# The first loads of an eight-core attention kernel: another order, other semaphores, a second issuing queue

## The chip, the cores and the metric

The kernel runs on the eight cores of one Trainium2 chip. Every core computes two of the sixteen sequences, loads all weights itself, and no core waits for another. The metric is the device time of the slowest core in microseconds. Cores 0 to 3 are one die, cores 4 to 7 the other.

## The reference

`x` is 16 sequences of 256 tokens with 128 features, all in float32. Two blocks follow one another, each between a layer norm of its input and a layer norm of its output, with the input added:

```python
x = x + layernorm(attention(layernorm(x)))     # 16 heads of 8, no mask
x = x + layernorm(six_layers(layernorm(x)))    # 6 x (local attention, feed forward)

# attention(x), cut
xd      = (x @ W_down).reshape(b, t, 16, 8)
keys    = einsum('bthk,hik->bthi', xd, tokeys) * scale
queries = einsum('bthk,hik->bthi', xd, toqueries) * scale
values  = einsum('bthk,hik->bthi', xd, tovalues)
attn    = softmax(einsum('bqhs,bkhs->bhqk', queries, keys))
out     = einsum('bhqk,bkhs->bqhs', attn, values).reshape(b, t, 128)
return out @ W_unify + b_unify
```

The six layers work on windows of 32 tokens with 16 heads of 64, with rotary tables and normed queries and keys; the change does not touch them.

## The kernel before

The program is written out engine by engine, with a semaphore for each hand-over, and has four parts in time. They are called here the head, the attention stage, the deep stage and the end.

In the head, DMAs bring x and the constants from HBM, and two things are prepared. The first is the fold of the weights: TensorE multiplies `w_down` (128x128) with `qk_pad` (128x1024, the per-head query and key matrices spread out by the host) and with `v_block` (128x128), so that later one multiplication goes from x straight to queries, keys and values. This is `a_fold_weights`; ScalarE takes its three results out of PSUM in `a_take_weights`. The second is the layer norm of x, by sequence c = 0, 1: VectorE centres it (`ln_centre`, L1427 to L1429, which waits for `in_x[c]`), ScalarE squares it (`ln_square`, L909), VectorE sums (`ln_variance`, L1435 and L1436), GpSimd raises to the power -0.5 (`ln_power`, L1235), VectorE scales into `a_x` (`a_scale_x`, L1445). For each sequence TensorE then transposes `a_x` with the identity matrix (`a_turn_x`, L396), ScalarE takes the result (`a_take_x`, L923), and TensorE projects it (`a_project`, L414). ScalarE rounds the upper part of queries and keys (`a_upper_parts`, L931, which reads `parts_at`), and VectorE forms the rest (`a_split`, L1455 and L1456, which reads it too).

The attention stage then runs eight items (two sequences by four groups of four heads) in slots: scores, maxima, second scores, exponentials, mixing, and for each sequence a normalisation, `a_unify` with `w_unify` and the bias `b_unify`. The deep stage runs 24 units (six layers, two token tiles, two sequences); its first matmul is the projection of L595.

Queues. SyncE (SP) issues all loads in one order: x of sequence 0, `w_down`, `qk_pad`, `v_block`, x of sequence 1, `w_unify`, `parts`, `b_unify`, `ident`, `mask`, `rope`, `columns`, then the weights of layers 0 and 1. A DMA adds 16 to its semaphore when it has landed. Six of them share `in_first` and three share `in_const`. Who waits for these: the fold, ScalarE ahead of `a_take_weights`, and VectorE ahead of `a_split(0)` for all six of `in_first`; `a_turn_x(0)` and much later VectorE's mask casts for all three of `in_const`.

Each engine works through its list in the order written. VectorE: `ln_centre(0)`, `ln_variance(0)`, `a_scale_x(0)`, the same three for sequence 1, the wait, `a_split(0)`, `a_split(1)`, the slots. ScalarE: a table load, `ln_square(0)`, `ln_square(1)`, the wait, `a_take_weights`, `a_take_x(0)`, `a_upper_parts(0)` and `(1)`, the slots. TensorE: `a_fold_weights`, `a_turn_x(0)`, `a_project(0)`, `a_project_v(0)`, `a_project(1)`, the slots. GpSimd: `ln_power(0)` and `(1)`, then four memsets of areas of the deep stage, which are waited for just ahead of that stage.

Of the kernel before, what the change touches and what calls it, by code (L numbers as in the profile page):

```python
# [16 lines left out]
P = 128  # L17
# [50 lines left out]
def build(nc, x, w_down, qk_pad, v_block, w_unify, b_unify, w_qkv, w_o, scales, w1, w2, columns,  # L68
# [7 lines left out]
    with ctx:  # L76
# [3 lines left out]
        def sem(name):  # L80
            return ctx.enter_context(nc.semaphore(name))
# [36 lines left out]
        with nc.sbuf_tensor("a_qk", [P, SIDES, A_DEEP, TOKENS], f32r) as a_qk:  # L118
# [81 lines left out]

        in_x = [sem(f"in_x{c}") for c in range(SEQS)]
        in_const, in_first, in_cols = sem("in_const"), sem("in_first"), sem("in_cols")
        in_q, in_k, in_v, in_o, in_scales, in_w1, in_w2 = (
            [sem(f"{name}{i}") for i in range(2)]
            for name in ("in_q", "in_k", "in_v", "in_o", "in_scales", "in_w1", "in_w2"))
# [44 lines left out]
        y_eps_done, y_rstd_done, y_scaled = sem("y_eps_done"), sem("y_rstd_done"), sem("y_scaled")  # L250
        out_added, out_stored, mask_ready = sem("out_added"), sem("out_stored"), sem("mask_ready")

        CONST_LOADS, FIRST_LOADS = 3, 6
        HALF_ROWS = P // 2

        LAST_UNITS = range(UNITS - LAYER_UNITS, UNITS)
# [32 lines left out]

        @block.sync  # L290
        def _(sp):
            def load_x(c):

                rows = slice(c * LN_TILES, (c + 1) * LN_TILES)
                sp.dma_start(resid[:, rows, :], x.rearrange("(n p) d -> p n d", p=P)[:, rows, :]).then_inc(in_x[c], 16)

            def load_projections(layer):

                at = layer % 2
                sp.dma_start(scales_sb[:, at, :, :], scales[layer].rearrange("c d -> (c d)").partition_broadcast(P)  # L300
                             .rearrange("p (c d) -> p c d", c=4)).then_inc(in_scales[at], 16)
                for i, done in enumerate((in_q, in_k, in_v)):
                    cols = slice(i * INNER, (i + 1) * INNER)
                    sp.dma_start(w_qkv_sb[:, at, cols], w_qkv[layer, :, cols]).then_inc(done[at], 16)

            def load_rest(layer):

                at = layer % 2
                sp.dma_start(w_o_sb[:, at, :, :], w_o[layer].rearrange("(c p) n -> p c n", p=P)).then_inc(in_o[at], 16)
                sp.dma_start(w1_sb[:, at, :], w1[layer]).then_inc(in_w1[at], 16)  # L310
                sp.dma_start(w2_sb[:, at, :, :], w2[layer].rearrange("(c p) n -> p c n", p=P)).then_inc(in_w2[at], 16)

            load_x(0)
            sp.dma_start(w_down_sb, w_down).then_inc(in_first, 16)
            sp.dma_start(qk_pad_sb, qk_pad).then_inc(in_first, 16)
            sp.dma_start(v_block_sb, v_block).then_inc(in_first, 16)
            load_x(1)
            sp.dma_start(w_unify_sb, w_unify).then_inc(in_first, 16)
            sp.dma_start(parts_at[:, :], parts).then_inc(in_first, 16)
            sp.dma_start(b_unify_sb, b_unify.partition_broadcast(P)).then_inc(in_first, 16)  # L320
            sp.dma_start(ident_f[:, :], ident).then_inc(in_const, 16)
            sp.dma_start(mask_f[:, :], mask).then_inc(in_const, 16)
            sp.dma_start(rope_sb[:, :, :, :], rope).then_inc(in_const, 16)
            sp.dma_start(cols_sb[:, :, :], columns.rearrange("a p n -> p a n")).then_inc(in_cols, 16)
            for layer in range(2):
                load_projections(layer)
                load_rest(layer)

            def spread_band(u):


                layer, tile, seq = place_of(u)
                at = u % 2

                sp.wait_ge(probs_turned, u + 1)
                if u >= 2:
                    sp.wait_ge(mixed, u - 1)
                else:
                    sp.wait_ge(zero_ready, ZEROED)
                for w in range(TILE_WINDOWS):  # L340
                    src = slice(w * WINDOW, (w + 1) * WINDOW)
                    sp.dma_start(band[src, at, w, :], probs_t[src, 1, :]).then_inc(band_ready[at], 16)
                    if w > 0:
                        sp.dma_start(band[(w - 1) * WINDOW:w * WINDOW, at, w, :], probs_t[src, 0, :])\
                          .then_inc(band_ready[at], 16)
                    elif tile > 0:
                        sp.dma_start(band[P - WINDOW:P, at, TILE_WINDOWS, :], probs_t[src, 0, :])\
                          .then_inc(band_ready[at], 16)

            for u in range(UNITS):  # L350
                spread_band(u)
                layer, place = divmod(u + 1, LAYER_UNITS)
                if place == 0 and 2 <= layer + 1 < DEPTH:

                    sp.wait_ge(v_projected, u + 1)
                    sp.wait_ge(table_ready, layer * TILES)
                    load_projections(layer + 1)
                layer, place = divmod(u - 1, LAYER_UNITS)
                if place == 0 and 2 <= layer + 1 < DEPTH:

                    sp.wait_ge(unified, u - 1)
                    sp.wait_ge(ff_down, u - 1)
                    load_rest(layer + 1)
            for u in LAST_UNITS:
                _, tile, seq = place_of(u)

                sp.wait_ge(out_added, u - LAST_UNITS[0] + 1)
                sp.dma_start(out.rearrange("(n p) d -> p n d", p=P)[:, seq * TILES + tile, :],
                             resid[:, seq * TILES + tile, :]).then_inc(out_stored, 16)
            sp.wait_ge(out_stored, LAYER_UNITS * 16)  # L370
# [4 lines left out]
        def _(pe):  # L375
            mm = nc.tensor.matmul

            def a_fold_weights():

                pe.wait_ge(in_first, 16 * FIRST_LOADS)  # L380
                for i in range(2):
                    mm(rest[:, i * CHUNK:(i + 1) * CHUNK], w_down_sb[:, :], qk_pad_sb[:, i * CHUNK:(i + 1) * CHUNK],
                       start=True, stop=True).then_inc(a_w_ps, 1)
                mm(rest[:, 2 * CHUNK:2 * CHUNK + P], w_down_sb[:, :], v_block_sb[:, :], start=True, stop=True)\
                    .then_inc(a_w_ps, 1)

            def a_turn_x(n):
# [3 lines left out]
                if n > 0:  # L391
                    pe.wait_ge(a_v_sb, n)
                else:
                    pe.wait_ge(in_const, 16 * CONST_LOADS)
                for t in range(TILES):
                    last = mm(a_xt_at[:, t * P:(t + 1) * P], a_x[:, t, :], ident_f[:, :], start=True, stop=True,  # L396
                              is_transpose=True)
# [105 lines left out]

            def a_unify(n):

                pe.wait_ge(a_on_sb, n + 1)
                for t in range(TILES):
                    last = mm(a_y_at[:, t * P:(t + 1) * P], a_ot[:, t * P:(t + 1) * P], w_unify_sb[:, :],
# [393 lines left out]
        def _(act):  # L902
            av = nc.scalar.activation

            def ln_square(c):

                act.wait_ge(ln_centred, c + 1)
# [60 lines left out]
            def a_slot(i):  # L968
# [19 lines left out]
                elif i == 8:  # L988
                    square_seq(0, 1)

            nc.scalar.preload_act_table_set("natural_log_exp_and_others")
            for c in range(SEQS):
                ln_square(c)
            act.wait_ge(in_first, 16 * FIRST_LOADS)
            a_take_weights()
            a_take_x(0)
            a_upper_parts(0)
            a_upper_parts(1)
            for i in range(A_ITEMS + 2):
# [1033 lines left out]
```

## Time and profile before

| | us |
|---|---|
| device time, median of three runs | 570.66 |
| the three runs | 569.23, 570.66, 617.37 |
| span of the profiled execution (core 1, the slowest) | 577.2 |
| spans of all cores in it | 561.5 to 577.2 |
| busy on core 1: TensorE, VectorE, ScalarE, GpSimd | 493.9, 438.5, 336.4, 331.7 |

The busy times are sums over the whole span. The head, to which the change belongs, is less than the first twentieth of it, and has to be read from the timeline.

### The profile page before, as it was taken

How to read it: one execution, taken by the hardware profiler on the slowest of the kernel's cores; microseconds unless marked ns; L12 is line 12 of the kernel's file. 1: busy time of each engine (PE TensorE's matmuls, PEld its weight loads, DVE VectorE, ACT ScalarE, POOL GpSimd, SP SyncE). 2: the span in 40 equal slices, each digit the busy share in tenths (PEclk: the TensorE clock that was granted, in tenths of full speed). 3: DMA queues.
4: the chain of work that ended last, by engine and by line, in shares of the span. 5: the costliest groups of instructions: out<-in, count | busy, mean ns of one | idle time of the engine just before them, and what ended most of it. 6: DMA issues, size and time to landing. Idle time of an engine off the chain costs nothing. (4 is left out here: it accounts for less than half of the span.)

```text
span 577.2 us, 12719 instructions; the slowest of 8 cores (561.5 to 577.2 us)
## 1 busy us (share of the span) xinstructions
PE 493.9 (86%) x4630; PEld 343.7 (60%) x4630; DVE 438.5 (76%) x698; ACT 336.4 (58%) x576; POOL 331.7 (57%) x383
## 2 busy tenths in 40 slices
PE   2697676779999999999999999999999999997764
PEld 1454432447677676767766766667666677666653
DVE  3667567996867877966888889888988889887722
ACT  2255433545566567656657676677766777666442
POOL 3500016887566567656667767767677677677211
PEclk9879677997888888888899999999999999998995
DMA  8820000011104113116132071230522301110110
GB/s 142 266 84 1 1 1 0 2 33 33 38 6 151 34 24 85 39 38 119 33 76 70 2 153 36 51 90 6 133 58 57 80 11 38 35 33 0 43 47 5
DMA packets 24860, 31.06 MB, mean 54 GB/s; under 512 B 4704, under 2 KB 15712, under 8 KB 24800
## 3 DMA queue, kind: packets, MB, share of 16 engines
q1 hardware_dynamic: 24800, 30.25, 21.7%
q8 instruction: 38, 0.62, 0.4%
q14 instruction: 22, 0.18, 0.1%
HBM read 18.18 MB, written 0.26 MB: 32 GB/s over the span
## 5 line engine op out<-in xcount | busy, mean ns | idle before, releaser
L1295 POOL TENSOR_TENSOR area<-area 128x1024 f32<-128x1024 f32 x48 | 113.5, 2364 | 51.7 <-DVE area L1665 48.7
L595 PE MATMUL quad<-w_qkv_sb,shifted 128*128 128x512 f32 x192 | 100.5, 652 | 2.2 <-ACT shifted L1013 1.1
L1303 POOL TENSOR_TENSOR area<-area,rnorm 128x1024 f32<-128x1024 f32 x48 | 91.3, 1903 | 3.4
L638 PEld LDWEIGHTS rest<-ident_f,area 128*128 128x128 f32 x384 | 46.5, 146 | 42.8 <-issue 33.1
L638 PE MATMUL rest<-ident_f,area 128*128 128x128 f32 x384 | 63.2, 290 | 9.7 <-DVE k_bd L1679 2.8
L1309 POOL TENSOR_TENSOR area<-area,row_inv 128x1024 f32<-128x1024 f32 x24 | 45.6, 1902 | 42.1 <-DVE row_inv L1710 42.1
L1021 ACT ACTIVATE area<-quad 128x1024 f32<-128x1024 f32 x48 | 49.2, 1025 | 29.6 <-PE quad L595 29.3
L1648 DVE TENSOR_TENSOR area<-quad,table 128x1024 f32<-128x1024 f32 x48 | 58.4, 1217 | 5.9 <-ACT area L1021 4.9
L1665 DVE TENSOR_TENSOR area<-quad,table 128x1024 f32<-128x1024 f32 x48 | 58.3, 1215 | 3.9 <-ACT area L1021 3.7
L695 PE MATMUL rest<-band,v_sb 128*64 128x128 f32 x768 | 61.0, 294 | 0.1
L1635 DVE TENSOR_REDUCE sumsq<-area 128x16 f32<-128x1024 f32 x48 | 57.8, 1210 | 1.9
L718 PEld LDWEIGHTS rest<-att_t,w_o_sb 128*128 128x128 f32 x384 | 50.3, 206 | 14.1 <-issue 12.9
L1679 DVE COPY k_bd<-rest 64x512 f32<-64x512 f32 x48 | 33.3, 695 | 33.1 <-PE rest L638 32.9
L595 PEld LDWEIGHTS quad<-w_qkv_sb,shifted 128*128 128x128 f32 x192 | 36.4, 210 | 31.5 <-issue 30.1
L667 PE MATMUL rest<-k_bd,area 128*32 128x128 f32 x1536 | 54.7, 286 | 0.0
L759 PE MATMUL quad<-ff_xn,w_sb 128*128 128x128 f32 (+1 forms) x288 | 42.8, 304 | 13.7 <-ACT ff_xn L1097 13.0
L718 PE MATMUL rest<-att_t,w_o_sb 128*128 128x128 f32 x384 | 50.8, 290 | 3.2 <-DVE y_xc L1775 2.1
L610 PE MATMUL quad<-w_qkv_sb,shifted 128*128 128x512 f32 x96 | 48.6, 631 | 2.6 <-DVE area L1648 2.6
L667 PEld LDWEIGHTS rest<-k_bd,area 128*32 128x32 f32 x1536 | 41.2, 113 | 11.6 <-issue 11.6
L759 PEld LDWEIGHTS quad<-ff_xn,w_sb 128*128 128x128 f32 (+1 forms) x288 | 37.1, 198 | 18.4 <-ACT ff_xn L1097 13.4
L1049 ACT ACTIVATE area<-rest 128x512 f32<-128x512 f32 x48 | 28.6, 595 | 32.0 <-PE rest L638 32.0
L695 PEld LDWEIGHTS rest<-band,v_sb 128*64 128x64 f32 x768 | 44.4, 143 | 4.2 <-issue 4.0
(137 smaller groups left out, 863.7 us busy)
## 6 DMA issues: line engine op xcount, KB each, us to landing
band<-probs_t SPq DMA_DIRECT2D x180, 64.0 KB, 2.0
w_qkv_sb<-in_w_qkv SPq DMA_DIRECT2D x18, 512.0 KB, 10.4
w_o_sb<-in_w_o SPq DMA_DIRECT2D x6, 512.0 KB, 6.5
w_sb<-in_w SPq DMA_DIRECT2D x6, 341.0 KB, 6.8
w_sb<-in_w SPq DMA_DIRECT2D x6, 192.0 KB, 6.7
scales_sb<-in_scales SPq DMA_DIRECT2D x6, 128.0 KB, 7.3
area<-in_qk_pad SPq DMA_DIRECT2D x1, 512.0 KB, 4.3
resid<-in_x SPq DMA_DIRECT2D x2, 128.0 KB, 3.7
```

What stands on the lines that cost most here:

```text
L595: last = mm(unit_ps[side][:, i * CHUNK:(i + 1) * CHUNK], shifted[:, seq, tile * P:(tile + 1) * P], w_qkv_sb[:, layer % 2, at:at + CHUNK], ...
L638: last = mm(turn_ps[:, i * P:(i + 1) * P], rotated[:, u % 2, side, at:at + P], ident_f[:, :], start=True, stop=True, is_transpose=True)
L667: last = mm(wide_ps[w * WINDOW:(w + 1) * WINDOW, pair * P:(pair + 1) * P], q_t[:, u % 2, pair, w * WINDOW:(w + 1) * WINDOW], k_bd[:, seq, ...
L695: last = mm(wide_ps[rows, pair * P:(pair + 1) * P], v_sb[:, seq, tile, feats], band[:, u % 2, 0:TILE_WINDOWS, probs_of], start=True, stop= ...
L718: last = mm(out_ps[:, :], w_o_sb[:, layer % 2, pair, :], att_t[:, pair, :], start=pair == 0, stop=pair == PAIRS - 1)
L759: last = mm(to[0:rows, k, :], w1_sb[:, layer % 2, first + k * P:first + k * P + rows], ff_xn[:, :], start=True, stop=True)
L1021: av(squares[:, side, :], unit_ps[side], ACT.Square).then_inc(squared[side], 1)
L1295: tt(rotated[:, u % 2, side, :], rotated[:, u % 2, side, :], by_sin[:, side, :], ALU.add)\
L1303: tt(unit, unit, rnorm[:, side, :].unsqueeze(2).broadcast_to([P, HEADS, HEAD_DIM]), ALU.mult)\
L1635: red(sumsq[:, side, :], by_head(squares[:, side, :]), X, ALU.add).then_inc(summed[side], 1)
L1648: tt(by_head(rotated[:, u % 2, side, :]), by_head(unit_ps[side]), table[:, layer % 2, tile, 2 * side, :].unsqueeze(1).broadcast_to([P, HEA ...
L1665: tt(dst, src[:, :, ::-1, :], tab.unsqueeze(1).broadcast_to([P, HEADS, 2, HEAD_DIM // 2]), ALU.mult)\
```

## The change

Three semaphore groups take the place of two. `in_fold` has `qk_pad`, `w_down` and `v_block`, and the fold waits for it. `in_ident` has `ident`, and `a_turn_x(0)` waits for it. `in_first` keeps `w_unify`, `b_unify` and `parts`, and `in_const` keeps `mask` and `rope`. SP issues in the order `qk_pad`, `w_down`, `v_block`, `ident`, `w_unify`, `b_unify`, then as before. Both sequences of x and `parts` are issued by ScalarE, ahead of its table load. On ScalarE `ln_square(1)` and the wait for `in_first` move behind `a_take_x(0)`. `a_unify(0)` gets a wait for `in_first` on TensorE. VectorE's wait for `in_first` ahead of `a_split(0)` stays, with the new count.

```diff
--- before.py
+++ after.py
@@ -200,6 +200,7 @@
 
         in_x = [sem(f"in_x{c}") for c in range(SEQS)]
         in_const, in_first, in_cols = sem("in_const"), sem("in_first"), sem("in_cols")
+        in_fold, in_ident = sem("in_fold"), sem("in_ident")
         in_q, in_k, in_v, in_o, in_scales, in_w1, in_w2 = (
             [sem(f"{name}{i}") for i in range(2)]
             for name in ("in_q", "in_k", "in_v", "in_o", "in_scales", "in_w1", "in_w2"))
@@ -250,7 +251,7 @@
         y_eps_done, y_rstd_done, y_scaled = sem("y_eps_done"), sem("y_rstd_done"), sem("y_scaled")
         out_added, out_stored, mask_ready = sem("out_added"), sem("out_stored"), sem("mask_ready")
 
-        CONST_LOADS, FIRST_LOADS = 3, 6
+        CONST_LOADS, FIRST_LOADS, FOLD_LOADS = 2, 3, 3
         HALF_ROWS = P // 2
 
         LAST_UNITS = range(UNITS - LAYER_UNITS, UNITS)
@@ -289,11 +290,6 @@
 
         @block.sync
         def _(sp):
-            def load_x(c):
-
-                rows = slice(c * LN_TILES, (c + 1) * LN_TILES)
-                sp.dma_start(resid[:, rows, :], x.rearrange("(n p) d -> p n d", p=P)[:, rows, :]).then_inc(in_x[c], 16)
-
             def load_projections(layer):
 
                 at = layer % 2
@@ -310,15 +306,12 @@
                 sp.dma_start(w1_sb[:, at, :], w1[layer]).then_inc(in_w1[at], 16)
                 sp.dma_start(w2_sb[:, at, :, :], w2[layer].rearrange("(c p) n -> p c n", p=P)).then_inc(in_w2[at], 16)
 
-            load_x(0)
-            sp.dma_start(w_down_sb, w_down).then_inc(in_first, 16)
-            sp.dma_start(qk_pad_sb, qk_pad).then_inc(in_first, 16)
-            sp.dma_start(v_block_sb, v_block).then_inc(in_first, 16)
-            load_x(1)
+            sp.dma_start(qk_pad_sb, qk_pad).then_inc(in_fold, 16)
+            sp.dma_start(w_down_sb, w_down).then_inc(in_fold, 16)
+            sp.dma_start(v_block_sb, v_block).then_inc(in_fold, 16)
+            sp.dma_start(ident_f[:, :], ident).then_inc(in_ident, 16)
             sp.dma_start(w_unify_sb, w_unify).then_inc(in_first, 16)
-            sp.dma_start(parts_at[:, :], parts).then_inc(in_first, 16)
             sp.dma_start(b_unify_sb, b_unify.partition_broadcast(P)).then_inc(in_first, 16)
-            sp.dma_start(ident_f[:, :], ident).then_inc(in_const, 16)
             sp.dma_start(mask_f[:, :], mask).then_inc(in_const, 16)
             sp.dma_start(rope_sb[:, :, :, :], rope).then_inc(in_const, 16)
             sp.dma_start(cols_sb[:, :, :], columns.rearrange("a p n -> p a n")).then_inc(in_cols, 16)
@@ -377,7 +370,7 @@
 
             def a_fold_weights():
 
-                pe.wait_ge(in_first, 16 * FIRST_LOADS)
+                pe.wait_ge(in_fold, 16 * FOLD_LOADS)
                 for i in range(2):
                     mm(rest[:, i * CHUNK:(i + 1) * CHUNK], w_down_sb[:, :], qk_pad_sb[:, i * CHUNK:(i + 1) * CHUNK],
                        start=True, stop=True).then_inc(a_w_ps, 1)
@@ -391,7 +384,7 @@
                 if n > 0:
                     pe.wait_ge(a_v_sb, n)
                 else:
-                    pe.wait_ge(in_const, 16 * CONST_LOADS)
+                    pe.wait_ge(in_ident, 16)
                 for t in range(TILES):
                     last = mm(a_xt_at[:, t * P:(t + 1) * P], a_x[:, t, :], ident_f[:, :], start=True, stop=True,
                               is_transpose=True)
@@ -503,6 +496,8 @@
 
             def a_unify(n):
 
+                if n == 0:
+                    pe.wait_ge(in_first, 16 * FIRST_LOADS)
                 pe.wait_ge(a_on_sb, n + 1)
                 for t in range(TILES):
                     last = mm(a_y_at[:, t * P:(t + 1) * P], a_ot[:, t * P:(t + 1) * P], w_unify_sb[:, :],
@@ -902,6 +897,11 @@
         def _(act):
             av = nc.scalar.activation
 
+            def load_x(c):
+
+                rows = slice(c * LN_TILES, (c + 1) * LN_TILES)
+                act.dma_start(resid[:, rows, :], x.rearrange("(n p) d -> p n d", p=P)[:, rows, :]).then_inc(in_x[c], 16)
+
             def ln_square(c):
 
                 act.wait_ge(ln_centred, c + 1)
@@ -988,12 +988,15 @@
                 elif i == 8:
                     square_seq(0, 1)
 
+            for c in range(SEQS):
+                load_x(c)
+            act.dma_start(parts_at[:, :], parts).then_inc(in_first, 16)
             nc.scalar.preload_act_table_set("natural_log_exp_and_others")
-            for c in range(SEQS):
-                ln_square(c)
-            act.wait_ge(in_first, 16 * FIRST_LOADS)
+            ln_square(0)
             a_take_weights()
             a_take_x(0)
+            ln_square(1)
+            act.wait_ge(in_first, 16 * FIRST_LOADS)
             a_upper_parts(0)
             a_upper_parts(1)
             for i in range(A_ITEMS + 2):
```

## Rows read from the trace of the kernel before

**Rows 1.** Cores: us from first to last instruction, mean granted TensorE clock.

```profile
core 1: 577.2 us, clock 0.900
...
core 3: 561.5 us, clock 0.950
core 4: 567.9 us, clock 0.938
...
core 7: 567.6 us, clock 0.932
```

**Rows 2.** Stages of core 1: us, busy (x) by engine, PEclk, DMA share, GB/s.

```profile
2.00:4.00 2.00, 0.00 (x0) 0.00 (x0) 1.68 (x6) 0.01 (x1) 0.00 (x0) 1.00 0.98 113
4.00:6.00 2.00, 0.00 (x0) 0.00 (x0) 0.90 (x3) 0.42 (x1) 0.43 (x1) 1.00 0.88 290
```

**Rows 3.** Timelines of cores 3, 4, 7, the fold: start us, us, what [idle before].

```profile
8.21 3.78 PE L382 MATMUL rest<-area 128*128 128x512 f32 x4 [8.21 <-DMA area<-in_b_unify]
...
10.42 3.78 PE L382 MATMUL rest<-area 128*128 128x512 f32 x4 [10.42 <-DMA area<-in_b_unify]
...
9.84 3.47 PE L382 MATMUL rest<-area 128*128 128x512 f32 x4 [9.84 <-DMA area<-in_b_unify]
```

**Rows 4.** L595 to 130 us, cores 3, 4, 7: ns min/median/max, first to last start.

```profile
L595 PE MATMUL quad<-w_qkv_sb,shifted x32: 592/592/1222, 74.3 to 128.6; 128*128 128x512 f32 x32
...
L595 PE MATMUL quad<-w_qkv_sb,shifted x28: 592/594/1224, 81.7 to 119.9; 128*128 128x512 f32 x28
...
L595 PE MATMUL quad<-w_qkv_sb,shifted x28: 592/594/1223, 81.4 to 119.6; 128*128 128x512 f32 x28
```

**Rows 5.** The stage from 20 to 45 us on cores 3 and 7.

```profile
20.00:45.00 25.00, 20.05 (x144) 11.67 (x143) 19.11 (x40) 11.31 (x16) 2.64 (x1) 0.80 0.44 129
...
20.00:45.00 25.00, 21.50 (x112) 12.82 (x112) 16.70 (x33) 9.08 (x13) 4.24 (x1) 0.53 0.53 156
```

**Rows 6.** Timeline of core 1, the head.

```profile
0.72 1.28 ACT L991 ACT_TABLE_LOAD   x1 [0.72 <-PEq L2026]
...
2.19 0.43 SPq L316 DMA_DIRECT2D area<-in_v_block  x1
...
3.23 0.42 DVE L1427 TENSOR_REDUCE stat_sum<-resid 128x2 f32<-128x256 f32 x1 [0.21 <-DMA resid<-in_x]
...
4.35 0.42 ACT L909 ACTIVATE ln_sq<-ln_xc 128x256 f32<-128x256 f32 x1 [2.34 <-DVE ln_xc L1429]
4.59 0.43 SPq L321 DMA_DIRECT2D ident_f<-in_ident  x1
...
6.37 0.43 DVE L1445 TENSOR_TENSOR area<-ln_xc,stat_rstd 128x256 f32<-128x256 f32 x1 [0.96 <-POOL stat_rstd L1235]
...
10.41 3.78 PE L382 MATMUL rest<-area 128*128 128x512 f32 x4 [10.41 <-DMA area<-in_b_unify]
...
10.58 7.78 POOL L1255 MEMSET k_bd<- 128x9216 f32 x1
...
14.41 0.64 PE L396 MATMUL rest<-ident_f,area 128*128 128x128 f32 x2
...
15.09 0.38 ACT L923 ACTIVATE area<-rest 128x256 f32<-128x256 f32 x1
...
17.50 0.48 DVE L1455 SCALAR_TENSOR_TENSOR a_qk<-area,parts_at,rest 128x256 fp32r<-128x256 f32 x1 [1.89 <-ACT area L931]
```

**Rows 7.** DMA issues of cores 4, 7, 1: KB each, us from issue to landing.

```profile
area<-in_v_block SPq DMA_DIRECT2D x1, 64.0 KB, 4.5
...
area<-in_v_block SPq DMA_DIRECT2D x1, 64.0 KB, 5.4
...
ident_f<-in_ident SPq DMA_DIRECT2D x1, 64.0 KB, 5.5
```

**Rows 8.** Timelines of cores 4 and 7: x's second half arrives.

```profile
8.42 0.42 DVE L1427 TENSOR_REDUCE stat_sum<-resid 128x2 f32<-128x256 f32 x1 [1.17 <-DMA resid<-in_x]
...
9.18 0.42 DVE L1427 TENSOR_REDUCE stat_sum<-resid 128x2 f32<-128x256 f32 x1 [2.11 <-DMA resid<-in_x]
```

## The prediction, made before the changed kernel ran

> **What bounds the kernel now.** I read the cores first [rows 1]. Core 1, on which the page is made, took 577.2 us and is no measure of the ordinary run: its mean granted clock was 0.900, while cores 3, 4 and 7 had 0.932 to 0.950 and ended at 561.5 to 567.9 us [rows 1]. The lowest of the three runs is 569.23 us, 1.3 us above the last of those cores; the median, 570.66 us, is 2.8 us above it. So the sum is made for core 4 (567.9 us), and 2.8 us of what lies outside and between runs are added again at the end. The same sum on the profiled core starts from 577.2 us.
>
> Next I asked whether the first microseconds count at all. The fold begins at 8.21, 10.42 and 9.84 us on cores 3, 4 and 7 [rows 3], and the first projection of the deep stage at 74.3, 81.7 and 81.4 us [rows 4]. From there to the end the cores took 487.2, 486.2 and 486.2 us. That rest is the same within 1.0 us, whenever it begins, so a microsecond gained before it is a microsecond at the end. The stretch between fold and first projection took 66.1, 71.3 and 71.6 us. Its two sizes go with the clock: from 20 to 45 us the mean grant was 0.80 on core 3 and 0.53, nearly all of it at the lower of the two levels (1.2 GHz), on core 7 [rows 5]. The end is set by the core where start and stretch add up worst, today cores 4 and 7.
>
> Last, the head itself, on core 1 [rows 6]. TensorE does nothing until 10.41 us. What released it is the landing of b_unify, the last of the six loads on in_first, though the fold reads only w_down, qk_pad and v_block. From the fold a chain runs without slack: 4.00 us to the first transpose of x, ScalarE takes x at 15.09 for 0.38 us (end 15.47); TensorE projects, ScalarE takes the upper parts, and VectorE splits at 17.50 us. Meanwhile a_x had been ready at 6.80 us (6.37 plus 0.43), 7.6 us ahead of its transpose.
>
> **The fold's earlier start.** The fold now waits for three loads of its own, moved up by one place on SP, x having left it. An issue of 0.43 us with a gap of 0.04 behind it [rows 6] makes v_block's issue about 0.5 us earlier. Lower bound: v_block lands as it does now, less those 0.5 us. It lands at 2.19 [rows 6] plus 4.5 and 5.4, that is 6.7 and 7.6 us, on cores 4 and 7 [rows 7]; this gives 6.2 and 7.1. Upper bound: the three loads land only when both halves of x have landed too, as all of these 896 KB share the same engines. The second half is in at 8.42 and 9.18 us on cores 4 and 7 [rows 8]. From 2 to 4 us the engines were busy all the time and moved only 113 GB/s, then 290 GB/s [rows 2]: x and w_down come in short rows, qk_pad in long ones, so the bytes of x do count. I take the middle of the bounds for the two cores that decide, 7.3 and 8.1, mean 7.7, against 10.42 and 9.84, mean 10.1. That is 2.4 us, and I round up to 2.6, because the transfers also begin with long rows rather than with short ones. Both ends: 10.1 less 6.65 is 3.5 us, 10.1 less 8.8 is 1.3 us.
>
> **x from the scalar queue.** Three issues precede the table load on ScalarE. No row shows one there; SP's cost 0.47 us with their gap, so 3 x 0.47 = 1.41 us, and the table load ends at 3.41 instead of 2.00 us [rows 6]. Its cover is ln_square(0), which starts at 4.35 us: 2.35 us of room. It costs nothing, and if an issue took over 0.78 us the excess would delay only a_x, which has the 7.6 us above. x is issued first again, but now beside qk_pad. At worst its first half arrives with everything else, at 8.42 us on core 4 instead of shortly before 3.23 us. a_x follows x by 3.57 us (3.23 to 6.80), so 12.0 at worst, against a fold that in this case starts at 8.4 and ends 4.00 later, at 12.4. Taken as 5 us for x, a middle value, a_x is ready at 8.6, hidden by a fold from 7.3 to 11.3. If x were late alone, every microsecond beyond 7.7 us would cost one.
>
> The Trainium skill (DMA: Bandwidth & Descriptors, Issuing engines are not separate DMA queues) says that transfers from SP and ScalarE run on the same 16 engines and interleave, so a second queue saves only issue time. Nothing in the trace of before can show two queues. By that rule the fold's start is the upper bound above; the first rival is that case.
>
> **ident, the rest of in_first, in_const.** ident's landing (4.59 plus 5.5, about 10.1 us [rows 6, 7]) precedes the transpose by 4.3 us now; issued as the fourth on SP instead of the ninth, some 2.4 us sooner, it is in by about 8 us, before the fold's end. Should it land as today, it would still precede it. in_first now gates upper parts(0) and VectorE's split. b_unify is issued about 1 us sooner, so it lands at about 9.4 us on core 1, and is wanted after take_x(0), which ends 5.06 us behind the fold's start, at 12.4 for a fold from 7.3: cost nothing, 3.0 us of cover. a_unify's new wait is behind both. Mask and rope are off the transpose, which came straight behind the fold's last matmul and had not waited for them. The loads of layers 0 and 1 issue about 1.4 us sooner (three issues left SP), and their first reader is the projection near 80 us: nothing.
>
> **ln_square(1) behind take_x(0).** This is the one loss. Now it runs long before. After the change it starts at the end of take_x(0), T. From the start of ln_square to the end of a_scale_x took 2.45 us for the first half (4.35 to 6.80), and VectorE has this ahead of split(0) in its order. So split(0) starts at T + 2.5; on core 1 it did at T + 2.03 (15.47 to 17.50). Cost 0.45 us on the path. Lower bound zero, on a core whose projection is slower than that; upper 0.5. I take 0.4. Behind it wait split(1), the second projection, the scores. VectorE's wait in ln_variance(1) holds only a_scale_x(1) and the splits. GpSimd's second ln_power moves by some 4 us and pushes the memsets behind it (k_bd's starts at 10.58 and takes 7.78 us [rows 6]); k_bd's then starts near 14 us, and even with as much again for the band's they are done by 30 us; they are first wanted just ahead of the first projection, at 74 us or later [rows 4]: nothing.
>
> **Sum.** 2.6 less 0.4 is 2.2 us. Core 4: 567.9 - 2.2 = 565.7. With the 2.8 us: 568.5 us. Profiled core 1, at its low grant: 577.2 - 2.2 = 575.0.
>
> **Rivals.** *The second queue brings no order (little gain).* x shares with the fold's loads throughout, and the fold starts at 8.8 on the deciding cores: 1.3 - 0.4 = 0.9 us gained, 569.8 us. For it: 290 GB/s and a full share of the engines. Against it: v_block landed 1.7 and 1.6 us ahead of x's second half on cores 4 and 7 [rows 7, 8], so order survives to some extent. Chance 0.2.
>
> *A longer half-clock stretch (slower).* The stretch between fold and first projection varies by 5.5 us (66.1 to 71.6) with the clock [rows 3, 4], and starting the work 2.6 us sooner moves its pauses against whatever lets the grant fall to half. If the deciding core loses another half of that range, 2.75 us, it cancels the 2.2, and a full 5.5 gives 571.8 us. It decides from 2.2 us on. For it: eight cores, and the worst one sets the end. Against it: cores 4 and 7 started 0.6 us apart and lost the same, so 71.6 may be the usual worst. Chance 0.15.
>
> *A kinder clock.* The same mechanism the other way: no core takes the long form, the worst stretch is about 68 us, between the two sizes, and another 3.5 us go: 565.0 us. Chance 0.15.
>
> *The head does not carry.* Only if something later came at a fixed time. Nothing in the head or the stretch behind it has one: each wait there is for the instruction before. It would leave 570.7 us. Chance 0.03.
>
> **How the numbers follow.** The forecast, 0.47: 568.5, with its own range 567.3 (3.5 gained) to 569.8. Taking in rivals to 572 above and, below, the kinder clock with the larger gain (565.0 - 1.3 = 563.7), the range is 563.8 to 572.0. Two per cent are 11.4 us, about what a measurement of this kernel can tell from no change; no case reaches it, and what is left is a stretch of lower grant like the one on core 1, coming or going: faster 0.03, same 0.93, slower 0.04.
>
> **What would show it.** Right: the fold's first matmul waits for a fold load and starts at 6.2 to 8.8 us on all cores; a_x ready before the fold ends; split(0) about 2.5 us after take_x(0); the first projection about 2 us sooner on most cores; 486 us behind it. Wrong: x's first half after 7.5 us and the transpose waiting for a_x; ScalarE's table load beyond 4.4 us; the transpose waiting for ident; a fold start unchanged near 10; or a stretch from fold to projection above 73 us on some core.

## The result and the profile after

The changed kernel takes 571.81 us (median of 12 runs), the kernel before 570.51 us (median of 12). The ratio is 1.0038 with a 95% interval of 1.002 to 1.0055. In some executions, of either kernel, the cores of one die get a lower clock and take longer; the ratios leave such executions out and the medians do not, which is why 1.0038 (2.2 us) is more than the two medians differ by. The forecast of 568.5 us had the wrong direction: the kernel is slower by 0.2 to 0.55%, where a gain of 0.4% was expected. The measured time still lies inside the stated range, and the change is within 2%.

| | before | after |
|---|---|---|
| median | 570.51 us | 571.81 us |
| slowest core of the profiled execution (before: cores 0 and 1, with a granted clock of 0.903 and 0.900, left out) | 567.9 us | 569.8 us |
| fold starts, mean of 8 cores | 9.95 us | 6.97 us |
| first a_split starts, mean of 8 cores | 17.0 us | 14.1 us |
| from there to the first projection of the deep stage, mean | 61.4 us | 67.3 us |
| duration of VectorE's first cast in a_cut_max (the step that splits the maxima into a rounded upper part and a rest) | 0.17 to 1.49 us | 5.00 to 5.30 us |

The spans and clocks of the cores of the changed kernel, answering to [rows 1]:

```profile
core 3: 569.8 us, clock 0.930
core 4: 568.6 us, clock 0.932
...
core 7: 568.8 us, clock 0.926
```

The first projection on cores 3, 4 and 7 (first number behind the durations), answering to [rows 4]:

```profile
L590 PE MATMUL quad<-w_qkv_sb,shifted x28: 592/594/1223, 83.6 to 121.8; 128*128 128x512 f32 x28
...
L590 PE MATMUL quad<-w_qkv_sb,shifted x28: 592/594/1221, 82.3 to 120.5; 128*128 128x512 f32 x28
...
L590 PE MATMUL quad<-w_qkv_sb,shifted x28: 592/595/1220, 82.8 to 119.8; 128*128 128x512 f32 x28
```

From 83.6, 82.3 and 82.8 us to the ends at 569.8, 568.6 and 568.8 us are 486.2, 486.3 and 486.0 us. The long rest is what it was. On core 3 the first projection is 9.3 us later than before, on cores 4 and 7 0.6 and 1.4 us. The loss therefore lies ahead of it, and behind the head, which was shortened.

The head of core 3 in the changed kernel, from the timeline (start us, duration us, engine, line, what), answering to [rows 6]:

```profile
0.72 0.98 ACTq L903 DMA_DIRECT2D resid<-in_x  x2
...
2.26 1.28 ACT L994 ACT_TABLE_LOAD   x1 [2.26 <-issue]
...
7.00 0.42 DVE L1430 TENSOR_REDUCE stat_sum<-resid 128x2 f32<-128x256 f32 x1 [3.99 <-DMA resid<-in_x]
...
7.74 3.78 PE L375 MATMUL rest<-area 128*128 128x512 f32 x4 [7.74 <-DMA area<-in_v_block]
...
10.15 0.43 DVE L1448 TENSOR_TENSOR area<-ln_xc,stat_rstd 128x256 f32<-128x256 f32 x1 [0.96 <-POOL stat_rstd L1238]
...
11.68 0.38 PE L389 MATMUL rest<-ident_f,area 128*128 128x128 f32 x2
...
12.21 0.39 ACT L923 ACTIVATE area<-rest 128x256 f32<-128x256 f32 x1
12.47 0.43 ACT L909 ACTIVATE ln_sq<-ln_xc 128x256 f32<-128x256 f32 x1
...
14.34 7.78 POOL L1258 MEMSET k_bd<- 128x9216 f32 x1
14.42 0.43 DVE L1448 TENSOR_TENSOR area<-ln_xc,stat_rstd 128x256 f32<-128x256 f32 x1 [0.87 <-POOL stat_rstd L1238]
14.77 0.47 DVE L1458 SCALAR_TENSOR_TENSOR a_qk<-area,parts_at,rest 128x256 fp32r<-128x256 f32 x1
...
18.43 0.42 DVE L1465 COPY area<-rest 128x256 f32<-128x256 f32 x1
...
21.14 5.30 DVE L1486 CAST a_max_hi<-a_max 128x8 fp32r<-128x8 f32 x1
...
22.06 4.36 POOL L1259 MEMSET band<- 128x5120 f32 x1
...
26.48 0.17 DVE L1487 COPY a_nmax<-a_max_hi 128x8 f32<-128x8 f32 x1
```

The head works as the diff says. ScalarE issues x first and its table load starts at 2.26 us; the fold starts at 7.74 us; the transpose of x follows at 11.68 us and the split at 14.77 us. Then VectorE's cast, a copy of eight numbers per partition into fp32r, starts at 21.14 us and takes 5.30 us, up to 26.44. Read it beside GpSimd: the memset of k_bd runs from 14.34 to 22.12 us and that of band from 22.06 to 26.42 us. The cast ends 0.02 us behind the second memset. Who waits for VectorE in that time, from the waits of core 3 between 20 and 30 us (engine, line, waited for: us in total, times, longest):

```profile
ACT area L938 <- PE rest L459: 8.1, 1, 8.1
PEld rest L442 <- DVE a_nmax L1488: 6.0, 1, 6.0
PE rest L442 <- DVE a_qk L1459: 5.7, 1, 5.7
```

TensorE's weight load stands 6.0 us for the maxima (a_nmax), its matmul 5.7 us for the split that VectorE does behind them, and ScalarE 8.1 us for the scores behind both. All eight cores show such a cast. On core 7, whose fold starts at 6.09 us:

```profile
6.09 3.78 PE L375 MATMUL rest<-area 128*128 128x512 f32 x4 [6.09 <-DMA area<-in_v_block]
...
19.67 5.30 DVE L1486 CAST a_max_hi<-a_max 128x8 fp32r<-128x8 f32 x1
...
20.58 4.37 POOL L1259 MEMSET band<- 128x5120 f32 x1
```

The kernel before had the same thing in small, in a row that the prediction did not look at. On its core 7 (cast and memset of band):

```profile
19.88 4.37 POOL L1256 MEMSET band<- 128x5120 f32 x1
...
22.78 1.49 DVE L1483 CAST a_max_hi<-a_max 128x8 fp32r<-128x8 f32 x1
```

The memset ends at 24.25 us and the cast, due at 22.78, at 24.27. On cores 0, 3 and 5 it took 0.62, 0.92 and 0.68 us, on the other four 0.17 us, and there the memset was over when it was due. Before, the cast came due at about the memset's end. The change brought the cast forward by about 3 us and, by moving ln_square(1) and with it the second ln_power ahead of the memsets, put the memsets back by 2.3 us on average (k_bd's from 11.3 to 13.6 us). Together that is a collision of 5 us. In the cores' means: 2.9 us are gained up to the split; behind it the cast waits 5.1 us, where it waited 0.4 us before, and another 1.2 us are lost, which go with the clock (see the first experiment). So the first projection comes 3.0 us later (78.4 to 81.3 us). In the slowest core, which sets the time, 2.2 us of that are left.

### The profile page after: what moved, and what is told of

Same layout as the page of the kernel before. It is cut to its first block and busy times, and to the rows that moved or that the text cites. A ratio compares the mean times of both kernels' runs of the same rounds, so it can differ in the third digit from the quotient of the medians.

```text
span 569.8 us, 12720 instructions; the slowest of 8 cores (564.1 to 569.8 us)
## 1 busy us (share of the span) xinstructions
PE 478.1 (84%) x4630; PEld 330.9 (58%) x4630; DVE 443.5 (78%) x698; ACT 335.4 (59%) x576; POOL 331.7 (58%) x383
## 5 line engine op out<-in xcount | busy, mean ns | idle before, releaser
L590 PE MATMUL quad<-w_qkv_sb,shifted 128*128 128x512 f32 x192 | 94.8, 620 | 1.8 <-ACT shifted L1016 1.1
L633 PE MATMUL rest<-ident_f,area 128*128 128x128 f32 x384 | 61.4, 283 | 11.9 <-DVE k_bd L1682 5.5
L633 PEld LDWEIGHTS rest<-ident_f,area 128*128 128x128 f32 x384 | 44.8, 143 | 45.2 <-issue 33.3
L690 PE MATMUL rest<-band,v_sb 128*64 128x128 f32 x768 | 57.3, 282 | 0.1
L713 PEld LDWEIGHTS rest<-att_t,w_o_sb 128*128 128x128 f32 x384 | 47.9, 197 | 13.3 <-issue 12.1
L662 PE MATMUL rest<-k_bd,area 128*32 128x128 f32 x1536 | 52.7, 279 | 0.0
L713 PE MATMUL rest<-att_t,w_o_sb 128*128 128x128 f32 x384 | 48.6, 281 | 3.3 <-DVE y_xc L1778 2.1
L754 PE MATMUL quad<-ff_xn,w_sb 128*128 128x128 f32 (+1 forms) x288 | 39.4, 288 | 13.7 <-ACT ff_xn L1100 13.7
L605 PE MATMUL quad<-w_qkv_sb,shifted 128*128 128x512 f32 x96 | 45.4, 595 | 3.9 <-DVE area L1651 3.9
L1721 DVE STREAM_TRANSPOSE probs_t<-area 128x1024 f32<-128x1024 f32 x24 | 29.8, 1244 | 19.7 <-POOL area L1312 19.6
L754 PEld LDWEIGHTS quad<-ff_xn,w_sb 128*128 128x128 f32 (+1 forms) x288 | 34.1, 184 | 18.1 <-ACT ff_xn L1100 13.0
```

Of the source, the lines that this page charges most:

```text
L590: last = mm(unit_ps[side][:, i * CHUNK:(i + 1) * CHUNK], shifted[:, seq, tile * P:(tile + 1) * P], w_qkv_sb[:, layer % 2, at:at + CHUNK], ...
L633: last = mm(turn_ps[:, i * P:(i + 1) * P], rotated[:, u % 2, side, at:at + P], ident_f[:, :], start=True, stop=True, is_transpose=True)
L662: last = mm(wide_ps[w * WINDOW:(w + 1) * WINDOW, pair * P:(pair + 1) * P], q_t[:, u % 2, pair, w * WINDOW:(w + 1) * WINDOW], k_bd[:, seq, ...
L690: last = mm(wide_ps[rows, pair * P:(pair + 1) * P], v_sb[:, seq, tile, feats], band[:, u % 2, 0:TILE_WINDOWS, probs_of], start=True, stop= ...
L713: last = mm(out_ps[:, :], w_o_sb[:, layer % 2, pair, :], att_t[:, pair, :], start=pair == 0, stop=pair == PAIRS - 1)
L754: last = mm(to[0:rows, k, :], w1_sb[:, layer % 2, first + k * P:first + k * P + rows], ff_xn[:, :], start=True, stop=True)
```

## The experiments

The theories, as the expectations name them. A: the cast waits for GpSimd's memset. B: the half-clock stretch between fold and projection grows because work starts earlier; this was the rival on the slower side. C: x arrives late beside qk_pad.

**The cast as a tensor_tensor**, in the changed kernel:

```diff
-                then(nc.vector.tensor_copy(a_max_hi[:, :, :], a_max[:, :, :]))
-                nc.vector.tensor_copy(to[:, :, :, A_MAX_ROW], a_max_hi[:, :, :].bitcast(f32))
+                then(tt(a_max_hi[:, :, :], a_max[:, :, :], a_max[:, :, :], ALU.max))
+                tt(to[:, :, :, A_MAX_ROW], a_max_hi[:, :, :].bitcast(f32), a_max_hi[:, :, :].bitcast(f32), ALU.max)
```

> The changed kernel with the two small copies of a_cut_max written as tensor_tensor (max of a value with itself), so that VectorE has no copy or cast from SBUF to SBUF in the attention stage. Theory A (the collision): the first cast, 5.0 to 5.3 us on every core of the changed kernel, waits for GpSimd's memset of band to end; a tensor_tensor does not, so this instruction takes about 0.2 us while the same memset runs, the stretch from fold to first projection gets 5 us shorter on every core, and the time is about 571.8 - 5.1 = 566.7 us, 0.993 of before. Theory B (the clock): the half-clock stretch starts earlier because the work starts earlier, and the long cast is only idle time shown as busy; nothing of that is touched here, so about 571.8 us. Theory C (x comes late beside qk_pad): also 571.8 us.

Measured: 566.4 us, ratio 0.9931 (0.9906 to 0.9957). Core 3 at the same place, timeline:

```profile
20.88 0.17 DVE L1486 TENSOR_TENSOR a_max_hi<-a_max 128x8 fp32r<-128x8 f32 x1
...
21.80 4.36 POOL L1259 MEMSET band<- 128x5120 f32 x1
```

The instruction takes 0.17 us while k_bd's memset is running (14.08 to 21.86 us on this core), and band's follows at 21.80. The first projection on cores 3 and 7:

```profile
L590 PE MATMUL quad<-w_qkv_sb,shifted x29: 592/595/1221, 76.4 to 129.9; 128*128 128x512 f32 x29
...
L590 PE MATMUL quad<-w_qkv_sb,shifted x32: 592/592/1221, 71.0 to 126.8; 128*128 128x512 f32 x32
```

It came at 83.6 and 82.8 us with the cast; over all cores the mean went from 81.3 to 74.2 us. So the two copies, worth 0.34 us of work, carried the whole loss and hid the whole gain. Theory A stands, with its size; C falls, since x is loaded as in the changed kernel. B falls as the main cause: the split-to-projection stretch is 60.3 us on average with the fold at 6.8 us, against 61.4 us in the kernel before. The clock did take part. The stage from 20 to 45 us on core 7 (last columns: granted clock, DMA share, GB/s), first the changed kernel, then this one:

```profile
20.00:45.00 25.00, 17.97 (x98) 10.20 (x94) 17.30 (x28) 7.33 (x10) 4.94 (x2) 0.51 0.40 128
```

```profile
20.00:45.00 25.00, 20.69 (x175) 12.03 (x175) 19.38 (x42) 12.70 (x18) 5.10 (x2) 0.85 0.40 122
```

In the kernel in which TensorE stood and waited for VectorE, the grant of this stage was almost wholly at the lower level, 1.2 GHz (0.51); without the wait it was at 2.4 GHz for most of it (0.85). Core 7 is one of the three cores that gained most: over all cores the stage had 0.50 to 0.66 with the wait and 0.62 to 0.86 without. On average the stretch is 7.0 us shorter in this run, and the cast's wait explains 5.1 us of that. That the remaining 1.9 us are the clock's is argued from these grants; no run separates them.

**ln_square(1) late, alone**, in the kernel before:

```diff
-            for c in range(SEQS):
-                ln_square(c)
+            ln_square(0)
             act.wait_ge(in_first, 16 * FIRST_LOADS)
             a_take_weights()
             a_take_x(0)
+            ln_square(1)
```

> The kernel before with one part of the change alone: ln_square(1) behind a_take_x(0) on ScalarE; all loads and semaphores as before. Theory A: GpSimd's second ln_power and so its two memsets move from about 10.6 to about 17.5 us, the band's ends near 29.6 us, and the first cast, due at about 24.3 us, waits 5.3 us: slower than before by 0.4 (a_scale_x(1) ahead of the split) plus 5.3 less the 0.5 us that it waits on average before, about 575.7 us, ratio 1.009. Theory B: the fold starts as late as before, so the clock goes as before and only the 0.4 us are lost: 571 us, ratio 1.001. Theory C: nothing but 0.4 us either.

Measured: 575.88 us, ratio 1.0096 (1.006 to 1.0132). On core 2:

```profile
26.34 5.31 DVE L1483 CAST a_max_hi<-a_max 128x8 fp32r<-128x8 f32 x1
27.26 4.36 POOL L1256 MEMSET band<- 128x5120 f32 x1
```

One moved ScalarE instruction of 0.42 us, with all loads as they were, costs 5.5 us (3.4 to 7.5 by the interval), because GpSimd's power and the memsets stand behind it. This part of the change does the harm by itself: the new order of the loads and the second queue are not needed for it. What the earlier fold does without it is the next experiment.

**The two semaphores alone**, in the kernel before: in_fold and in_ident, the loads in the old order on SP, and both ln_square ahead of the weights. With them go ScalarE's wait for in_first, now behind a_take_x(0), and the wait of a_unify(0). The edit, cut:

```diff
-            sp.dma_start(qk_pad_sb, qk_pad).then_inc(in_first, 16)
+            sp.dma_start(qk_pad_sb, qk_pad).then_inc(in_fold, 16)
...
-                pe.wait_ge(in_first, 16 * FIRST_LOADS)
+                pe.wait_ge(in_fold, 16 * FOLD_LOADS)
...
-                    pe.wait_ge(in_const, 16 * CONST_LOADS)
+                    pe.wait_ge(in_ident, 16)
```

> The kernel before with in_fold and in_ident alone: the same order of loads on SP, ln_square(0) and (1) ahead of the weights as before. The fold starts when v_block lands, 6.5 to 7.7 us. Theory A: the memsets end at 22.6 to 24.3 us as before and the first cast, due at about 21, waits for that end; it can be done only some 0.6 us sooner than before on average, so about 570.0 us, ratio 0.999. Theory B: work from 7 us at the same loads loses what the changed kernel loses to the clock: 571 to 573 us. Theory C: x first as before, so the whole head gain of about 2.7 us arrives: 567.8 us.

Measured: 569.36 us, ratio 0.9995 (0.9977 to 1.0013). On core 4:

```profile
7.47 3.78 PE L383 MATMUL rest<-area 128*128 128x512 f32 x4 [7.47 <-DMA area<-in_v_block]
...
19.53 4.36 POOL L1259 MEMSET band<- 128x5120 f32 x1
...
21.23 2.69 DVE L1486 CAST a_max_hi<-a_max 128x8 fp32r<-128x8 f32 x1
```

The fold starts at 7.47 us here instead of 10.42, and 2.5 of the 3 us are lost 14 us later: the cast, due at 21.23, waits until the memset ends. On seven of the eight cores the cast takes 1.7 to 2.7 us. The end of the memset is a time that the fold does not move. By itself this run does not tell theory A from B at the lower end of B's 571 to 573 us, which the interval touches (up to 571.2 us); it does rule out C's 567.8 us.

**The two semaphores with the tensor_tensor edit:**

> The same as the run with the two semaphores alone, with a_cut_max's copies written as tensor_tensor. Theory A: no wait for the memset is left, the head's gain of about 2.7 us arrives and the 0.5 us that the cast waited before is gone as well: about 567.4 us, ratio 0.9945; near the changed kernel with the same edit. Theory B: as without that edit, 571 to 573 us. Theory C: as without that edit, 567.8 us.

Measured: 567.48 us, ratio 0.9946 (0.9924 to 0.9967). With the wait gone the head's gain reaches the end, at the size expected by theory A; C's 567.8 us lies inside the interval too, but C expected it without this edit as well. The changed kernel with the same edit has 0.9931 (0.9906 to 0.9957). The intervals overlap over most of their width, so no gain of the second queue and the new order beyond the semaphores is shown.

**The tensor_tensor edit alone**, in the kernel before:

> The kernel before with a_cut_max's two copies written as tensor_tensor and nothing else. Theory A (the wait for GpSimd's memset is what the edit takes away): before, the first cast waited 0.45, 0.75, 0.5 and 1.3 us on cores 0, 3, 5 and 7 and nothing on the others, core 4 among them, which ends last beside core 7: at most 0.5 us gained, about 570.3 us, ratio 0.999. Rival (the edited instructions are cheaper wherever they stand): the 4 to 5 us that the edit gave in the changed kernel come here too, about 566 us, ratio 0.992.

Measured: 570.48 us, ratio 0.9995 (0.9977 to 1.0012). The edit is worth nothing that can be measured where the cast hardly meets a memset, and the rival's 0.992 lies outside the interval. So it is the wait that it takes away and not work.

**The memsets in pieces**, in the changed kernel with its casts: 16 memsets of 576 elements for k_bd, 10 of 512 for band.

```diff
-            nc.gpsimd.memset(k_bd[:, :, :, :, :], 0.0).then_inc(zero_ready, 1)
-            nc.gpsimd.memset(band[:, :, :, :], 0.0).then_inc(zero_ready, 1)
+            for s in range(SEQS):
+                for p in range(PAIRS):
+                    nc.gpsimd.memset(k_bd[:, s, p, :, :], 0.0).then_inc(zero_ready, 1)
+            for at in range(2):
+                for w in range(TILE_WINDOWS + 1):
+                    nc.gpsimd.memset(band[:, at, w, :], 0.0).then_inc(zero_ready, 1)
```

> The changed kernel with its casts as they are, and GpSimd's two long memsets cut into 16 pieces of 576 and 10 of 512 elements a partition, same order, same bytes. Theory A1 (the wait is for the instruction in flight): the first cast waits for one piece, at most about 0.5 us, then goes in between: 571.8 - 4.8 = 567.0 us, ratio 0.993. Theory A2 (GpSimd keeps what it holds as long as it has memsets queued): the cast waits until the last piece ends, 5 us or more: 571.8 us, ratio 1.003.

Measured: 571.5 us, ratio 1.0023 (1.0001 to 1.0044). Core 0 (three lines) and core 4 (two), first cast, the group of band's pieces, and on core 0 the copy behind the cast:

```profile
22.69 1.73 DVE L1490 CAST a_max_hi<-a_max 128x8 fp32r<-128x8 f32 x1
...
23.86 4.73 POOL L1263 MEMSET band<- 128x512 f32 x10
...
24.45 0.46 DVE L1491 COPY a_nmax<-a_max_hi 128x8 f32<-128x8 f32 x1
...
21.28 6.15 DVE L1490 CAST a_max_hi<-a_max 128x8 fp32r<-128x8 f32 x1
...
22.72 4.69 POOL L1263 MEMSET band<- 128x512 f32 x10
```

Neither theory holds on every core. On five the cast took 6.0 to 6.2 us, to the end of the last piece. On three (0, 5 and 6) it got in after the first piece of band and took 1.6 to 2.0 us; the copy behind it then took 0.46 us beside the next pieces, where it takes 0.17 us otherwise. The cast never got in between two pieces of k_bd. Small pieces are no remedy here; what decides between the two cases stays open.

**k_bd's memset early**, in the changed kernel with its casts:

```diff
+            pool.wait_ge(dve_step, 2 * SEQS + 1)
+            nc.gpsimd.memset(k_bd[:, :, :, :, :], 0.0).then_inc(zero_ready, 1)
             for c in range(SEQS):
                 ln_power(c)
...
-            nc.gpsimd.memset(k_bd[:, :, :, :, :], 0.0).then_inc(zero_ready, 1)
```

> The changed kernel with its casts as they are, and the long memset of k_bd ahead of the first ln_power on GpSimd, behind VectorE's own memsets: about 3 to 10.8 us. The band's memset then runs from about 14.5 to 19 us and is over before the first cast is due at 19.5 to 21.7. Theory A for every single-input operation of VectorE from SBUF to SBUF: the cast takes 0.2 us, but the small tensor_scalar of ln_centre(0), due at about 6 to 7.4 us, now waits until 10.8 and so makes a_x late, by up to 3 us behind the fold: about 566.4 + 3.2 = 569.6 us, ratio 0.999. If only casts wait, nothing is late except the second ln_power, and it is 566.5 us, ratio 0.993.

Measured: median 572.89 us, ratio 0.9973 (0.9953 to 0.9993), which on 570.4 us is 568.9 us. The case that only casts wait (0.993) lies outside the interval. Core 0, timeline:

```profile
3.14 7.78 POOL L1254 MEMSET k_bd<- 128x9216 f32 x1 [2.32 <-DVE a_nmax L1598]
...
5.43 0.42 DVE L1431 TENSOR_REDUCE stat_sum<-resid 128x2 f32<-128x256 f32 x1 [2.42 <-DMA resid<-in_x]
...
5.89 5.05 DVE L1432 TENSOR_SCALAR stat_mean<-stat_sum 128x2 f32<-128x2 f32 x1
...
10.97 0.42 DVE L1433 TENSOR_TENSOR ln_xc<-resid,stat_mean 128x256 f32<-128x256 f32 x1
...
16.73 4.36 POOL L1260 MEMSET band<- 128x5120 f32 x1
...
25.33 0.17 DVE L1487 CAST a_max_hi<-a_max 128x8 fp32r<-128x8 f32 x1
```

This moves the collision to another pair. The tensor_reduce runs at 5.43 us in 0.42 us beside the memset. The tensor_scalar behind it, on two numbers per partition, takes 5.05 us and ends at 10.94, when the memset (3.14 plus 7.78) ends at 10.92. On all eight cores this tensor_scalar (3.60 to 5.36 us) ends with the memset. The cast, with band's memset over at 21.1 us, takes 0.17 us. So it is not the cast or its place: a cast, a copy (0.46 us in the run before) and a tensor_scalar from SBUF to SBUF wait for a memset of GpSimd. A reduce (0.42 us here) and a tensor_tensor (0.17 us in the first experiment) do not, and neither does the copy out of PSUM at 18.43 us on core 3 of the changed kernel (0.42 us beside k_bd's memset, as long as without one).

**a_split(0) first**, in the changed kernel with the tensor_tensor edit:

```diff
             ln_centre(1)
-            ln_variance(1)
-            a_scale_x(1)
             dve.wait_ge(in_first, 16 * FIRST_LOADS)
             a_split(0)
+            ln_variance(1)
+            a_scale_x(1)
             a_split(1)
```

> The changed kernel with the tensor_tensor edit, and on VectorE a_split(0) ahead of ln_variance(1) and a_scale_x(1). It prices the loss that the prediction put at 0.4 us (a_split(0) waiting for the second half's chain). If it is that, the first split comes 0.4 us sooner after take_x(0) and the time is 566.4 - 0.4 = 566.0 us; if the projection hides most of it, 0.1 us and 566.3. Both are below what the runs can tell apart in total, so the trace decides.

Measured: 565.82 us, ratio 0.9909 (0.9884 to 0.9934), the lowest of all. Core 3:

```profile
12.79 0.39 ACT L923 ACTIVATE area<-rest 128x256 f32<-128x256 f32 x1
...
15.26 0.48 DVE L1458 SCALAR_TENSOR_TENSOR a_qk<-area,parts_at,rest 128x256 fp32r<-128x256 f32 x1 [3.82 <-ACT area L931]
```

From take_x(0) to the split are 2.47 us here (12.79 to 15.26), and 2.56 us in the changed kernel (12.21 to 14.77) as in the tensor_tensor run (11.95 to 14.51). What a_scale_x(1) costs in front of the split is 0.09 us on this core, not 0.4. Over the cores the split of the changed kernel starts 0.19 us behind the end of a_upper_parts(0) on six and 0.10 us on two, and in this run 0.10 us on all, so the cost is 0.09 us or nothing. The intervals of this run and of the tensor_tensor run overlap, so that it is the faster of the two is not shown in the totals.

All runs side by side; means over the eight cores of the profiled executions:

| kernel | ratio to before | first split, us | split to projection, us | first cast, us |
|---|---|---|---|---|
| before | 1 | 17.0 | 61.4 | 0.17 to 1.49 |
| changed | 1.0038 | 14.1 | 67.3 | 5.0 to 5.3 |
| changed, tensor_tensor | 0.9931 | 13.9 | 60.3 | 0.17 |
| changed, tensor_tensor, split first | 0.9909 | 14.6 | 60.8 | 0.17 |
| changed, memsets in pieces | 1.0023 | 14.4 | 65.8 | 1.6 to 6.2 |
| changed, k_bd's memset early | 0.9973 | 17.8 | 61.2 | 0.17 |
| before, ln_square(1) late | 1.0096 | 17.3 | 67.3 | 5.1 to 5.3 |
| before, semaphores | 0.9995 | 15.4 | 63.3 | 0.17 to 2.7 |
| before, semaphores, tensor_tensor | 0.9946 | 15.3 | 59.5 | 0.17 |
| before, tensor_tensor | 0.9995 | 17.6 | 60.6 | 0.17 |

## Why the prediction was wrong, step by step

**What bounds the kernel.** Right. The 486 us behind the first projection were the same within 1.8 us (485.6 to 487.4) on every core of every kernel, but for cores 0 and 1 in the profile of before (granted clock 0.903 and 0.900), and what changed ahead of it came through.

**The fold's earlier start.** Right in mechanism, too careful in size: 6.97 us on average, and 6.22 and 6.09 us on cores 4 and 7, where 7.3 and 8.1 were taken; core 7 is 1.0 us below its lower bound of 7.1. The gain over all cores was 3.0 us against 2.6, on cores 4 and 7 it was 4.2 and 3.8 us.

**x from the scalar queue.** Right. The table load started at 2.26 us and ended at 3.54 against 3.41 forecast, with x's first half behind it. x did suffer beside qk_pad; us from issue to landing on core 3, the two halves of x taken together:

```profile
resid<-in_x ACTq DMA_DIRECT2D x2, 128.0 KB, 6.2
...
area<-in_v_block SPq DMA_DIRECT2D x1, 64.0 KB, 6.1
```

It took 6.2 us from issue to landing here and 4.6 to 6.5 us over the cores, where the kernel before had 3.7 to 4.6. a_x was ready at 10.58 us on core 3, 1.1 us ahead of its transpose (0.9 to 1.5 us over the cores), where core 1 of before had 7.6 us to spare. The Trainium skill (DMA: Bandwidth & Descriptors, Issuing engines are not separate DMA queues) says that DMAs of different issuing engines interleave on the same DMA engines; the trace agrees. With x's first half read at 7.00 us, its second half in at about 7.4 (issued at 1.2) and v_block in at 7.74, they ended nearly together. That is the condition of the first rival, but not its price: its fold start of 8.8 us was read from a kernel in which SP issued x's second half at 2.66 us (core 1), and both halves are now issued by 1.7 us. The fold started at 6.2 and 6.1 us on the same cores.

**ident, in_first, in_const.** Right: no row of the head waits for any of them. The cover was thinner than the 3.0 us put down: on core 7 b_unify, issued at about 3.05 us, took 7.4 us and landed some 0.7 us ahead of the end of a_take_x(0).

**ln_square(1) behind take_x(0): the step that failed.** Its direct cost was put at 0.4 us and is 0.09 us or nothing. Its indirect cost was put at nothing. The prediction named the chain, "GpSimd's second ln_power moves by some 4 us and pushes the memsets behind it", and then asked only who reads what the memsets write, at 74 us. It did not ask what a long GpSimd instruction keeps from running beside it. The cast's wait is 5.1 us per core, and it outweighs the 2.9 us by which the first split came sooner. Without the moved ln_square the earlier fold runs into the memset's end all the same, with casts of 1.7 to 2.7 us; with it the wait is 5 us or more whatever the loads do. A rule in the Trainium skill (SBUF — State Buffer, Who interferes with whom) speaks against this step: a VectorE copy, cast or tensor_scalar that can use two ports shares a port pair with GpSimd, and the one that comes second fully blocks, while a tensor_reduce and, against a GpSimd operation that only writes, a tensor_tensor do not. Every one of these is seen in the runs above, as durations; the ports themselves no row shows. By that page the pair belongs to the instruction that came first, for the whole of it, and the other one waits until it finishes. Here the cast of core 3 outlasted the k_bd memset, which was in flight when it came, by the whole of the next one: its 5.30 us are more than band's memset takes alone (4.36 us). The measurement decides: it waited for both.

**The rivals.** The forecast, the little-gain case and the kinder clock all missed. "The head does not carry" was given 0.03 on the ground that nothing in the head or the stretch comes at a fixed time. This is the second statement that failed: in the run with the semaphores alone the memset's end is such a time, and the gain does not reach the end (ratio 0.9995). The half-clock rival named the right sign and the right stretch of the trace, and its signature (a stretch from fold to projection above 73 us) is there: 75.9, 76.1 and 76.7 us on cores 3, 4 and 7. But it named the wrong cause. With the clock free to do the same and the cast out of the way, the stretch shrinks to 64.5 to 69.6 us. The clock adds at most about 2 us to the wait; it does not make it. Its sum is wrong as well: a full 5.5 us on top of 568.5 are 574.0 us, and the 571.8 us written there take the gain of 2.2 us off twice. The upper end of the range, 572.0 us, rests on that figure. That the measured 571.81 us falls on it, and inside the range, is luck: another mechanism led there.

## What to carry to other kernels

When an edit moves an instruction on one engine, follow the queue of every engine that waits for it, and for each long instruction that shifts ask two things: who reads its result, and what runs beside it at the new time. A wait such as this cast's is not in the list of waits; it shows as a duration, so compare the longest with the median of each small VectorE operation (here 172 ns median, 1485 ns maximum on core 7 of the kernel before). The same earlier start is worth nothing with the memset in its way and 0.5 to 0.7% without, so clear the way first and then shorten the head.

## What the runs showed of the hardware that was not expected

A VectorE cast on 8 numbers per partition waited across the boundary of two GpSimd memsets, 5.30 us in all, although the first ended 0.98 us after it had come. With the two cut into 26 short memsets it took up to 6.15 us on five cores, and 1.6 to 2.0 us on three. A tensor_scalar on two numbers per partition took 5.05 us, up to the end of a memset of 7.78 us. A tensor_tensor doing the work of the cast took 0.17 us in each of the four kernels that had it, in two of them with k_bd's memset in flight on every core.
